# Late products of the fourth unit: six half tiles of weights in place of two whole ones, and other slots

**Profile.** How to read it: one execution, slowest core, us unless ns; L and a number is a source line. 1 busy time by engine, 2 the same in 40 slices (tenths; PEclk the granted TensorE clock), 3 DMA queues, 4 the chain that set the end, 5 groups by cost and what they waited for, 6 DMA issues and landing times.

```text
span 3580.5 us, 30101 instructions
## 1 busy us (share of the span) xinstructions
PE 3125.9 (87%) x8668; PEld 1610.5 (45%) x8668; DVE 2565.3 (72%) x2715; ACT 1567.4 (44%) x2778; POOL 1807.8 (50%) x758
## 2 busy tenths in 40 slices
PE   3699999698899999889999998899999778677787
PEld 1344444585344445663444466544444323223375
DVE  2545643343999994559999935699998588888734
ACT  2232330343566663335666532366665333434221
POOL 6134110000888882028888810388887377777500
PEclk9899999898999999989999998899999889899898
DMA  8334300232011113331111133111111134234252
GB/s 219 62 69 92 72 21 24 96 100 70 25 45 45 45 50 112 125 123 40 45 44 43 45 136 112 58 45 45 45 46 57 42 101 150 89 103 130 85 179 77
DMA packets 98464, 278.72 MB, mean 78 GB/s; under 512 B 11142, under 2 KB 27072, under 8 KB 98240
## 3 DMA queue, kind: packets, MB, share of 16 engines
q1 hardware_dynamic: 89152, 243.99, 20.4%
q0 software_dynamic: 9216, 33.56, 4.8%
HBM read 239.76 MB, written 37.75 MB: 78 GB/s over the span
## 4 chain that ended last, share of the span: by engine, by line
PE 34%; DVE 26%; ACT 8%; issue 8%; DMA 3%; POOL 1%; ACTq 1%; DVEq 1%; POOLq 0%; SPq 0%
DVE l_ps L1810 17%; PE l_ps L1199 12%; PE l_ps L1362 11%; DVE l_g L1828 7%; PE l_ps L1335 4%; PE l_ps L1288 3%; PE l_ps L1212 3%; DMA l_ring<-in_w_out 2%; ACT l_ps L1582 2%; ACT L1483 1%; POOL l_dBu L1172 1%; ACT l_s L1437 1%; ACT l_spl L1439 1%; ACT l_taps L1449 1%; PE l_ps L1193 1%
## 5 line engine op out<-in xcount | busy, mean ns | idle before, releaser
L1172 POOL TENSOR_TENSOR l_dBu<-l_s,l_rep 128x2048 f32<-128x2048 f32 x256 | 1162.0, 4540 | 55.7 <-DVE l_ps L1810 55.4
L1335 PE MATMUL l_ps<-l_g,l_ident 128*128 128x512 f32 x1536 | 798.7, 646 | 177.9 <-DVE l_g L1828 176.2
L1582 ACT ACTIVATE l_ps<-l_s,l_cols 128x512 f32<-128x512 f32 x1024 | 678.2, 683 | 423.5 <-DVE l_g L1828 390.9
L1212 PE MATMUL l_ps<-l_xT,l_ring 128*128 128x512 f32 x1536 | 701.2, 595 | 3.4 <-ACT l_u L1483 3.4
L1828 DVE TENSOR_TENSOR l_g<-l_ps,l_rep 128x1024 f32<-128x1024 f32 x512 | 626.0, 1223 | 27.4
L1810 DVE TENSOR_TENSOR_SCAN l_ps<-l_ps,l_state,l_dBu 128x512 f32<-128x512 f32 x512 | 631.0, 1276 | 6.8 <-ACT l_ps L1582 6.2
L1810 DVE TENSOR_TENSOR_SCAN l_ps<-l_ps,l_dBu 128x512 f32<-128x512 f32 x512 | 598.7, 1215 | 0.2
L1335 PEld LDWEIGHTS l_ps<-l_g,l_ident 128*128 128x128 f32 x1536 | 304.7, 205 | 617.8 <-issue 382.7
L1212 PEld LDWEIGHTS l_ps<-l_xT,l_ring 128*128 128x128 f32 x1536 | 287.9, 190 | 384.4 <-issue 382.2
L1164 POOL TENSOR_TENSOR l_s<-l_s,l_u 128x512 f32<-128x512 f32 x64 | 81.6, 1275 | 728.1 <-DVE l_rep L1782 728.1
L1157 POOL TENSOR_TENSOR l_g<-l_g 128x512 f32<-128x512 f32 x256 | 325.0, 1270 | 51.0 <-DVE l_g L1828 40.8
(11 more groups left out here) (219 smaller groups left out, 3891.1 us busy)
## 6 DMA issues: line engine op xcount, KB each, us to landing
l_ring<-in_w_in SPq DMA_DIRECT2D x128, 512.0 KB, 3.5
l_ring<-in_w_out SPq DMA_DIRECT2D x64, 512.0 KB, 3.5
l_w_out_rows<-in_w_out SPq DMA_DIRECT2D x48, 512.0 KB, 3.7
gated_y<-l_u SPq DMA_DIRECT2D x64, 256.0 KB, 2.0
l_ring<-ffn_weights SPq DMA_DIRECT2D x32, 512.0 KB, 3.4
l_yr<-gated_y SPq DMA_DIRECT2D x48, 256.0 KB, 2.6
l_g<-in_scales SPq DMA_DIRECT2D x24, 512.0 KB, 4.3
residual<-l_H SPq DMA_DIRECT2D x16, 512.0 KB, 2.6
```

Source lines behind the costliest of these rows:

```text
L1172: nc.gpsimd.tensor_tensor(dBu[:, q % 2, :, :], du[:, par, :].unsqueeze(1).to_broadcast([P, 4, BANK]), rep[:, 4 * q:4 * q + 4, :], ALU.mult ...
L1212: ins = nc.tensor.matmul(ps[:, bank, :], ring[:, slot, P * k:P * k + P], xT[:, k, :], start=(k == 0), stop=(k == KT - 1))
L1335: ins = nc.tensor.matmul(ps[:, YB, :], ident[:], g[:, p % 4, n, :], start=(at_ == 0 and n == 0), stop=(at_ == 7))
L1582: nc.scalar.activation(ps[:, HB + n % 4, :], delta[:, par, :], ACT.Exp, scale=column(j, A_0 + n))\
```

**Old kernel.**

| what | before |
|---|---|
| median of 3 runs (lowest to highest) | 3587.28 us (3586.81 to 3590.97) |
| profiled execution: time / span | 3582.38 us / 3580.5 us |
| busy over the span: TensorE, VectorE, ScalarE, GpSimd | 87%, 72%, 44%, 50% |
| mean granted TensorE clock | 0.943 |
| fourth unit's scan stage (2828 to 3404 us) | 576 us |
| in it busy: TensorE, VectorE, ScalarE, GpSimd | 434.40, 488.93, 214.76, 402.51 us |
| in it granted clock, DMA share | 0.89, 0.33 |

**Computes.**

```python
h = h + _L1_attn_ref(_layernorm(h, axis=-1), ...)
h = h + _L1_ffn_ref(_layernorm(h, axis=-1), L1_ffn_ternary, L1_ffn_scales)

def _L1_attn_ref(hidden_states, W_in, conv_w, conv_b, Wx, dt_ln_w, b_ln_w, c_ln_w, Wdt, dt_bias, A, D_param, W_out):
    ...
    def step(state, xs):
        d_t, B_t, C_t, u_t = xs
        dA = jnp.exp(d_t[..., None] * A)
        state = dA * state + (d_t * u_t)[..., None] * B_t[:, None, :]
        y_t = jnp.einsum('bdn,bn->bd', state, C_t)
        return (state, y_t)
    ...
    y = jnp.swapaxes(ys, 0, 1) + u * D_param
    y = y * jax.nn.silu(gate)
    return y @ W_out.T
```

**Patch.** The weights of a late step come as two halves of 512 columns (256 KB each) into six buffers: four are the old ring, two lie where the convolution's `up` and `taps` were, which are no longer used by then. Each matmul of a step waits for its half and frees it. The steps of the projection move to slots 2 to 13 (before 5 to 15), those of the feed-forward product to 26 to 31 (before 28 to 31), the turn to slot 23 (before 25). ScalarE's and VectorE's parts of the late work move to earlier places in their tiles.

```diff
@@ -742,10 +742,11 @@
 LATE = UNITS - 2
 LAST = UNITS - 1
 STEPS = DT + KT
-OUT_AT = {5: (0, 1), 6: (2,), 7: (3, 4), 8: (5,), 9: (6, 7), 10: (8,), 11: (9, 10), 12: (11,), 13: (12,),
-          14: (13, 14), 15: (15,)}
-FFN_AT = {28: (16, 17), 29: (18, 19), 30: (20, 21), 31: (22, 23)}
-TURN_AT = 25
+OUT_AT = {2: (0,), 3: (1, 2), 4: (3,), 5: (4, 5), 6: (6,), 7: (7, 8), 9: (9, 10), 10: (11,), 11: (12, 13),
+          12: (14,), 13: (15,)}
+FFN_AT = {26: (16,), 27: (17, 18), 28: (19,), 29: (20, 21), 30: (22,), 31: (23,)}
+TURN_AT = 23
+HALVES = 6
 
 
 def layer1(nc, a, h_dram, y_dram, wf_dram, out):
@@ -787,6 +788,7 @@
         ring = sb("l1_ring", [P, 2, HID])
         s3 = sb("l1_s3", [P, 4, BANK])
         spl = sb("l1_spl", [P, BANK])
+        up_at = nc.sbuf_base
         up = sb("l1_up", [P, TAPS - 1 + BANK])
         taps = sb("l1_taps", [P, TAPS, P])
         stats = sb("l1_stats", [P, 8, 2, 6])
@@ -834,6 +836,8 @@
         Htb = xT[:, 4:6, :].rearrange("p k t -> p (k t)")
         xTtb = xT[:, 6:8, :].rearrange("p k (a t) -> p (k a) t", t=P)
         sums = ps[:, UB:UB + 2, :].rearrange("p h n -> p (h n)")
+        halves = [ring[:, n // 2, BANK * (n % 2):BANK * (n % 2) + BANK] for n in range(4)]
+        halves += [at(f"late_half{n}", n * 2 * KB, [P, BANK], base=up_at)[:] for n in range(HALVES - 4)]
 
         def column(j, n):
             return cols[:, bass.ds(j, 1), n:n + 1].rearrange("p a n -> p (a n)")
@@ -910,7 +914,7 @@
         s_h4 = sem("h4")
         s_out = sem("out")
         s_wfs = [sem(f"ffn_stored{n}") for n in range(2)]
-        s_ltw = [sem(f"late_w{n}") for n in range(2)]
+        s_ltw = [sem(f"late_w{n}") for n in range(HALVES)]
         s_lty = sem("late_y")
         s_lth = sem("late_h")
         s_step = sem("late_step")
@@ -1012,15 +1016,15 @@
                         sp.wait_ge(s_pg, m + DT)
                         w_g(K + 1, j)
 
-                def late_w(n):
-
-                    if n >= UNITS * STEPS:
+                def late_w(q):
+
+                    if q >= UNITS * STEPS * 2:
                         return
-                    if n >= 2:
-                        sp.wait_ge(s_step, n - 1)
-                    i = n % STEPS
-                    sp.dma_start(ring[:, n % 2, :], a["w_out"][i, :, :] if i < DT else wf_dram[i - DT, :, :])\
-                        .then_inc(s_ltw[n % 2], 16)
+                    if q >= HALVES:
+                        sp.wait_ge(s_step, q - HALVES + 1)
+                    i, cols_ = q // 2 % STEPS, slice(BANK * (q % 2), BANK * (q % 2) + BANK)
+                    sp.dma_start(halves[q % HALVES], a["w_out"][i, :, cols_] if i < DT else wf_dram[i - DT, :, cols_])\
+                        .then_inc(s_ltw[q % HALVES], 16)
 
                 def late_y(tb):
 
@@ -1053,12 +1057,14 @@
                     if part == 3 and tb < 3:
                         late_y(tb + 1)
                     for n in steps[:len(steps) // 2]:
-                        late_w(n + 2)
+                        late_w(2 * n + HALVES)
+                        late_w(2 * n + HALVES + 1)
                     if j:
                         sp.wait_ge(s_y, m)
                         sp.dma_start(y_dram[m - 1, :, :], u[:, j - 1, :]).then_inc(s_ys[1 - j % 2], 16)
                     for n in steps[len(steps) // 2:]:
-                        late_w(n + 2)
+                        late_w(2 * n + HALVES)
+                        late_w(2 * n + HALVES + 1)
 
                 if K == LAST:
                     for j in range(DT):
@@ -1080,8 +1086,9 @@
                         sp.wait_ge(s_ys[n], 16 * (K + 1) * (DT // 2))
                     late_y(0)
                     late_h(0)
-                    late_w(0)
-                    late_w(1)
+                    sp.wait_ge(s_conv, (K + 2) * DT)
+                    for q in range(HALVES):
+                        late_w(q)
                     continue
                 for j in range(DT):
                     sp.wait_ge(s_ys[j % 2], 16 * (K * (DT // 2) + j // 2 + 1))
@@ -1277,7 +1284,6 @@
                 def late_step(n):
 
                     tb, i = n // STEPS, n % STEPS
-                    pe.wait_ge(s_ltw[n % 2], 16 * (n // 2 + 1))
                     if i == 0:
                         pe.wait_ge(s_lty, 16 * (tb + 1))
                         pe.wait_ge(s_lt4, tb)
@@ -1285,9 +1291,10 @@
                         pe.wait_ge(s_ltT, tb + 1)
                     rows_ = ytb[:, i, :] if i < DT else xTtb[:, i - DT, :]
                     for h in range(2):
-                        ins = nc.tensor.matmul(ps[:, UB + h, :], rows_, ring[:, n % 2, BANK * h:BANK * h + BANK],
-                                               start=(i in (0, DT)), stop=False)
-                    ins.then_inc(s_step, 1)
+                        q = 2 * n + h
+                        pe.wait_ge(s_ltw[q % HALVES], 16 * (q // HALVES + 1))
+                        nc.tensor.matmul(ps[:, UB + h, :], rows_, halves[q % HALVES],
+                                         start=(i in (0, DT)), stop=False).then_inc(s_step, 1)
 
                 def late_residual(done):
 
@@ -1543,16 +1550,16 @@
                 def late_copies(j, n):
 
                     tb, part = j // 4, j % 4
-                    if n == 8 and part == 0 and tb:
+                    if n == 5 and part == 0 and tb:
                         late_h4(tb - 1)
-                    if n == 8 and part == 2:
+                    if n == 5 and part == 2:
                         act.wait_ge(s_lto, tb + 1)
                         nc.scalar.activation(Htb, sums, ACT.Copy).then_inc(s_lt3, 1)
-                    if n == 14 and part == 2:
+                    if n == 13 and part == 2:
                         act.wait_ge(s_ltv, tb + 1)
                         step.link(nc.scalar.activation(lnv[:, 0:1], mv[:, 0, 1:2], ACT.Ln, bias=eps5[:]))
                         nc.scalar.activation(rstd[:, 0:1], lnv[:, 0:1], ACT.Exp, scale=-0.5).then_inc(s_ltr, 1)
-                    if n == 8 and part == 3:
+                    if n == 5 and part == 3:
                         act.wait_ge(s_ltt, tb + 1)
                         nc.scalar.activation(xTtb.rearrange("p k t -> p (k t)"), sums, ACT.Copy).then_inc(s_ltT, 1)
 
@@ -1789,13 +1796,13 @@
                 def late_norm(j, p):
 
                     tb, part = j // 4, j % 4
-                    if p == 5 and part == 2:
+                    if p == 3 and part == 2:
                         dve.wait_ge(s_lt3, tb + 1)
                         for h in range(2):
                             ins = nc.vector.bn_stats(stats[:, 0, h, :], Htb[:, BANK * h:BANK * h + BANK])
                         step.link(ins)
                         nc.vector.bn_aggr(mv[:, 0, :], stats[:, 0, :, :]).then_inc(s_ltv, 1)
-                    if p == 7 and part == 2:
+                    if p == 6 and part == 2:
                         dve.wait_ge(s_ltr, tb + 1)
                         ts_(Xtb, Htb, mv[:, 0, 0:1], rstd[:, 0:1], ALU.subtract, ALU.mult).then_inc(s_ltx, 1)
 
```

**Estimate beforehand.** VectorE was taken to bound the fourth unit's scan stage, waiting 70.6 us for TensorE's last sums; some 27 us would remain, about 43 us less, giving 3544 us, with 3524 to 3567 us in 8 of 10 cases.

**Effect.** Change in run time: -1.5%.

The kernel takes 3534.31 us after the change, the median of 4 runs (3531.7 to 3536.89), and 3587.9 us before it in 4 runs. The ratio is 0.9849 with a 95% interval of 0.9832 to 0.9866: 53.6 us less, 1.5%.

What follows compares the result with a forecast made beforehand.

Steps and rivals of the forecast that it cites:

- VectorE sets the pace and TensorE is late only at tile ends: Fourth unit's scan stage: VectorE busy 488.93 of 576 us; nearly all the rest is waiting 70.6 us for TensorE's last sums.
- About 43 us less, 3544 us: Fourth unit's scan stage: some 27 us of waits in place of 70.6; faster by over 0.2% given 0.90.
- Crowding makes 14.4 us a block: Before the change, late steps overfill three tile ends of a token block by 2.3, 4.7 and 7.4 us.
- The count: TensorE's work up to a tile end, 1.88 us a late step and 1.45 us a slot's sums, set against VectorE's time.
- the 2.3 us counted for slots 5 to 7: Before the change, 5 steps in slots 5 to 7: 9.4 + 4.3 us of TensorE against 11.5 us of VectorE.
- Waiting for weights is what is left above the count: Waiting for weights, 18.1 us for the projection's, makes up most of what four blocks show above 14.4 us each.
- The waits for transfers should nearly go with three steps ahead: With three steps of late weights loaded ahead, the scan stage's waits for transfers nearly vanish.
- What remains: 5.4 us a block and 1 to 2 us for the turn: After the change, slots 2 to 7 and 26 to 31 each 2.7 us too much, plus the turn before a tile's last sum.
- The other side: half of the 96 late steps at half clock: Thinner TensorE work keeps 48 late steps at half clock, 90 us back, about 3634 us; slower given 0.05.

**Why the prediction was right, and which of its terms were off.**

The main cause of the 53.6 us: in the fourth unit's scan stage VectorE no longer stands idle at tile ends for TensorE's last sum; that wait went from 70.6 to 18.9 us. It had two sources, weights that came late and too many late steps in too few slots (crowding), and neither explains it alone. With the six half tiles alone, in the old slots, the wait was 36.6 us and the kernel took 3552.33 us, against 3585.6 us for the kernel before: 34.0 us of the wait went with the late weights. With the new slots alone, and the old two whole tiles, the wait was 39.1 us (and 3.1 us were added at another instruction) and the kernel took 3562.72 us. In waits the two alone take away 34.0 and 28.4 us, both together 51.7 us, which is less than their sum: at the end of a block's second tile, where 5.0 to 6.7 us were lost, either alone leaves 0 to 0.93 us.

The forecast's sum held although its split was wrong: the 70.6 us were read from the trace, and only the remainder after the change was counted.

- *VectorE sets the pace and TensorE is late only at tile ends.* Right. VectorE's busy time in the stage stayed (488.93 and 490.35 us) and the time fell with its wait.
- *About 43 us less, 3544 us.* Right in sign; 3534.31 us lies in the range of 3524 to 3567 us, and the gain was 11 us larger.
- *Crowding makes 14.4 us a block, 57.6 of the 70.6 us.* Mis-sized. With weights always there, in the old slots, each of the second and third blocks waits 2.31 + 0.93 + 4.05 = 7.3 us, and the whole stage 36.6 us, of which some 8.6 us are a low clock and 10.12 us the last tile's end. The count took 1.88 us for a step, the length of a row of four matmuls; back to back they start every 1.72 us, and two sums of a slot every 0.86 us. The rows of the kernel before that the prediction used show it: the groups start at 3033.48, 3035.20 and 3036.92 us. The tile with 11 steps then needs 11 x 1.72 + 1.72 for the residual + 10.3 for its eight slots' sums (1.72 or 0.86 us each) + about 1 us, 31.9 us against VectorE's 30.6 us: 1.3 us too much, not 4.7 us, and 0.93 us was measured. The wait of 5.03 us at that end matched the count by chance: 4.1 us of it went when the weights were in time. So did the 2.3 us counted for slots 5 to 7, where 2.31 us were measured: an estimated 1.8 us of it is the low clock. The Trainium skill, "Perfetto Trace Analysis", section "Summary: the profiler window per engine type", has TensorE's end in the profile as an estimate. The trace does not contradict it, with 1.88 us by a row against 1.72 us from start to start: a row's end lies 0.16 us behind the next row's start.
- *Waiting for weights is what is left above the count.* Mis-sized the other way round: the prediction took 18.1 us from the waits of the matmuls for the projection's weights, and 34.0 us went with all late weights, where the matmul rows have 26.1 us (8.0 us for the feed-forward product's). The matmul rows show only part of such a delay. At the end of the second block's feed-forward steps they have 0.68 and 1.33 us, 2.01 us; the halves alone shortened TensorE's way there from 17.41 to 14.60 us, and VectorE's wait from 6.86 to 4.05 us, 2.81 us each. So at a crowded end the delay is passed on whole.
- *The waits for transfers should nearly go with three steps ahead.* Right: none is left in TensorE's waits. A third whole tile of 512 KB in place of the six halves gives the same (3533.85 us, 18.9 us of wait), and four halves in the old memory nearly so (3535.72 us, 22.0 us). Two whole tiles were too few: in the kernel before, tiles were in use again 3.4 and 5.0 us after their steps had ended (freed at 3102.13 and 3103.84 us, by the pace of 1.72 us, and used at 3105.54 and 3108.86 us), so two steps, the first of them 1.72 us long, took 5.1 to 6.7 us, 2.6 to 3.4 us a step, while nine steps in six of VectorE's slots want one each 2.55 us.
- *What remains: 5.4 us a block and 1 to 2 us for the turn, 27 us.* 18.9 us were measured. The end of slots 26 to 31 costs 0.93 us, not 2.7 us; the turn ahead of a tile's last sum costs nothing in three blocks and 0.29 us in one. The last tile's end costs 7.01 us, as no tile follows that could hide some 6 us of it; the prediction had no term for that. The end of slots 2 to 7 costs 2.63 us in three blocks, where 2.7 us were counted, and that match is chance too: with 1.72 us for a step the same count gives 0.3 us, and most of the 2.63 us is the clock, as the next point shows.
- *The other side: half of the 96 late steps at half clock, 90 us back, 3634 us.* It did not come at that size, but it came in small. After the change TensorE works back to back from the sums of slot 3 to the last sums of the tile that ends with slot 7. In the first block that took 20.71 us, and VectorE then waited 0.93 us; in each of the other three it took 22.40 us, and VectorE waited 2.63 us. The first and the second block (start us, us, instruction x count [idle before it]):

```profile
2848.94 1.99 PE L1342 MATMUL l_ps<-l_g,l_ident 128*128 128x512 f32 x4 [1.04 <-DVE l_g L1835]
2850.76 1.88 PE L1296 MATMUL l_ps<-l_ring,l_xT 128*128 128x512 f32 x4
...
2869.65 1.02 PE L1342 MATMUL l_ps<-l_g,l_ident 128*128 128x512 f32 x2
...
2978.01 3.20 PE L1342 MATMUL l_ps<-l_g,l_ident 128*128 128x512 f32 x4 [3.13 <-DVE l_g L1835]
2981.01 2.41 PE L1296 MATMUL l_ps<-l_ring,l_xT 128*128 128x512 f32 x4
...
3000.41 1.02 PE L1342 MATMUL l_ps<-l_g,l_ident 128*128 128x512 f32 x2
```

  The granted clock there (length, busy us of TensorE, weight load, VectorE, ScalarE, GpSimd with instructions, then clock, DMA share, GB/s):

```profile
2850.00:2871.00 21.00, 21.00 (x50) 9.13 (x49) 19.55 (x18) 5.42 (x9) 14.62 (x6) 1.00 0.57 184
2976.00:2981.00 5.00, 2.99 (x4) 1.21 (x5) 4.90 (x6) 1.30 (x2) 5.00 (x2) 0.76 0.43 140
2981.00:2986.00 5.00, 5.00 (x12) 2.32 (x11) 4.90 (x5) 1.91 (x3) 4.58 (x4) 0.89 0.59 197
```

  In the second block TensorE stood idle for 3.13 us, then the clock was low for one group of sums and part of a step, and these took 1.69 us more than in the first block; VectorE's wait is 1.70 us longer. In three blocks that is 5.1 of the 18.9 us. The stage's mean clock, 0.90, does not show it. No run changed the clock alone; that its 1.7 us are the difference is read from the rows of these two ends, which hold the same instructions.

What stays open is what part of the new slots' gain belongs to the slots themselves and what part to the moved work on ScalarE and VectorE, and whether a denser start of the block would keep the clock up; no run tried either.

**What to carry to other kernels.**

When two engines meet once in a tile, take the lateness of the slower one apart into "too much work in these slots" and "stands still in them" by a run that changes only the buffers; a count of work that happens to match one wait proves neither. When a stream of weights stalls, reckon the time from freeing a buffer to its next landing against the time between uses, and take either one more buffer or smaller pieces, whichever memory allows: here a third tile and twice as many halves did the same. Take the pace of back-to-back matmuls from start to start, not from the length of a row. And look at the granted clock at the very place where an engine is late: a mean over the stage hid 1.7 us at three tile ends.

**What the runs showed of the hardware that was not expected.**

Half the bytes do not land in half the time. The projection's weights of 512 KB landed a median 3.5 us after their issue before the change, halves of 256 KB 3.0 and 3.2 us after it (the profile's lists of transfers before, then after the change):

```profile
l_ring<-in_w_out SPq DMA_DIRECT2D x64, 512.0 KB, 3.5
...
l_ring<-in_w_out SPq DMA_DIRECT2D x88, 256.0 KB, 3.0
...
l_late_half<-in_w_out SPq DMA_DIRECT2D x40, 256.0 KB, 3.2
l_ring<-ffn_weights SPq DMA_DIRECT2D x40, 256.0 KB, 2.9
```

The Trainium skill, "DMA: Bandwidth & Descriptors", section "Anatomy of one DMA — SWDGE (gpsimd) path", gives a fixed part of about 2.0 us and a rest of bytes over 436 GB/s, for transfers that GpSimd issues; by that the halves would save an estimated 0.6 us. Here SyncE issues them, and the rows differ by 0.3 to 0.5 us, so the trace agrees with a large fixed part. The time to landing is not a matter of size alone: with three whole tiles loaded ahead, the projection's tiles of 512 KB landed a median 4.2 and 4.5 us after their issue.

TensorE's clock drops in the tile without late products and is back at its full level in the next. Two stretches after the change (length, busy us of TensorE, weight load, VectorE, ScalarE, GpSimd, with instructions, then granted clock, DMA share, GB/s):

```profile
3034.00:3064.00 30.00, 19.52 (x29) 7.76 (x30) 29.45 (x28) 10.79 (x18) 25.06 (x10) 0.67 0.03 9
3064.00:3097.00 33.00, 28.37 (x67) 11.83 (x65) 31.86 (x28) 13.57 (x21) 25.48 (x10) 1.00 0.54 166
```

In the first, with 29 matmuls in 30 us, the granted clock is 0.67 of 2.4 GHz, so between the levels of 1.2 and 2.4 GHz; in the second, with 67 in 33 us, it is 1.00, 2.4 GHz throughout. In the first six matmuls of sums take up to 5.49 us, in the second 2.81 us:

```profile
3051.16 5.49 PE L1342 MATMUL l_ps<-l_g,l_ident 128*128 128x512 f32 x6 [3.01 <-DVE l_g L1835]
...
3067.75 2.81 PE L1342 MATMUL l_ps<-l_g,l_ident 128*128 128x512 f32 x6 [1.48 <-DVE l_g L1835]
```

The slow matmuls cost nothing there, since TensorE has 3 us of idle time ahead of them. They cost 1.7 us where late steps follow them at once and VectorE needs the tile's last sum, as at the ends of slots 2 to 7 of three blocks.
